# The copies and squares of the attention output's second half at the front of a head's third step

### Which function is being tuned?

```python
x = x + 0.5 * ffn(layernorm(x))
q, k, v = rmsnorm(h @ Wq), rmsnorm(h @ Wk), h @ Wv      # h = layernorm(x), per head of 128
scores = q @ k.T / sqrt(128) + alibi_bias               # causal
y = softmax(scores) @ v
x = x + rmsnorm(y) @ Wproj                              # rmsnorm over the 128 channels of a head
x = x + 0.5 * ffn(layernorm(x))
```

### What does the change do?

In the third step of each head that has a head before it (15 of the 16), ScalarE's `y_hi` moves from the end of the step to the place right behind the high part of the transposed softmax rows, ahead of two copies of q, k, v rows, one exponential and the factors of the next head's q and k. On VectorE `y_lo` moves ahead of `bias_and_min`, and `y_quads` right behind it, ahead of the sum of the next head's q and k squares (`qk_sum`). The step after the last head keeps the old places.

```diff
@@ ScalarE, body
                     if att:
                         pt_hi(i, t)
+                    if prev and att and t == 2:
+                        y_hi(i - 1, 1)
                     if nxt and t < HB:
                         qkv_row(n, 2 * t)
...
                     if nxt and att and t == 2:
                         qk_rsqrt(n, 0)
-                    if prev and t == 2:
+                    if prev and not att and t == 2:
                         y_hi(i - 1, 1)
@@ VectorE, body
+                    if prev and att and t == 2:
+                        y_lo(i - 1, 1)
                     if att and t < TB - 2:
                         bias_and_min(i, par, t + 2)
+                    if prev and att and t == 2:
+                        y_quads(i - 1, 1)
...
-                    if prev and t == 2:
+                    if prev and not att and t == 2:
                         y_lo(i - 1, 1)
                         y_quads(i - 1, 1)
```

### Where does the old version spend its time?

One profiled execution on the slowest core, in us unless ns is written; L12 is line 12 of the kernel. 1 busy time (PEld: TensorE's weight loads), 2 busy tenths in 40 slices (PEclk: granted clock), 3 DMA queues, 4 the chain that ended last, 5 costly groups with the idle time before them and its releaser, 6 DMA issues.

```text
span 741.8 us, 13684 instructions
## 1 busy us (share of the span) xinstructions
PE 690.3 (93%) x4526; PEld 634.0 (85%) x4526; DVE 522.9 (70%) x1240; ACT 456.1 (61%) x1024; POOL 249.5 (34%) x155
## 2 busy tenths in 40 slices
PE   3999986999999999999999999999999998599997
PEld 2788876889999989999998999989999987468886
DVE  7866774567685857768586776867768596876665
ACT  5434364677676776767677685867767675443332
POOL 6401005345353543445345343543545330200000
PEclk9899997999999999999999999999999999989999
DMA  6100000000100000000000000000000000100000
GB/s 192 58 1 21 1 1 21 1 22 8 30 23 8 23 7 21 22 13 21 7 21 7 21 28 7 21 7 21 7 7 0 8 1 1 46 0 1 1 29 28
DMA packets 11391, 14.22 MB, mean 19 GB/s; under 512 B 1528, under 2 KB 8792, under 8 KB 11360
## 3 DMA queue, kind: packets, MB, share of 16 engines
q1 hardware_dynamic: 11360, 13.82, 6.1%
HBM read 12.72 MB, written 1.05 MB: 19 GB/s over the span
## 4 chain that ended last, share of the span: by engine, by line
PE 68%; DVE 11%; issue 11%; ACT 9%; POOL 1%; DVEq 1%; ACTq 0%; POOLq 0%
PE ps L1159 14%; PE ps L1191 12%; PE ps L1056 11%; PE ps L1140 10%; PE ps L1104 6%; PE ps L1169 5%; PE ps L1228 4%; PE ps L1209 3%; DVE pT_lo L909 2%; DVE y_q L936 2%; ACT pT_hi L598 1%; ACT ysq L620 1%; PE ps L1092 1%; PE ps L1035 1%; ACT qkv L592 1%
## 5 line engine op out<-in xcount | busy, mean ns | idle before, releaser
L909 DVE TENSOR_TENSOR pT_lo<-ps,pT_hi 128x512 fp32r<-128x512 f32 (+1 forms) x192 | 101.4, 549 | 82.5 <-ACT pT_hi L598 82.5
L585 ACT ACTIVATE srow<-srow,neg_max 128x128 f32<-128x128 f32 (+7 forms) x128 | 99.2, 775 | 58.4 <-DVE neg_max L898 58.3
L422 POOL TENSOR_TENSOR sq<-qkv 128x1024 f32<-128x1024 f32 x32 | 60.6, 1894 | 212.8 <-ACT qkv L592 212.8
L1140 PE MATMUL ps<-kT,qT_hi 128*128 128x512 f32 (+3 forms) x384 | 111.1, 371 | 13.0 <-DVE neg_max L898 9.9
L592 ACT ACTIVATE qkv<-ps 128x384 f32<-128x384 f32 x128 | 62.5, 489 | 80.1 <-PE ps L1159 78.1
L898 DVE CUSTOM_DVE_ANT_0 srow<-ps,alibi 128x128 f32<-128x128 f32 (+7 forms) x128 | 96.3, 753 | 1.8 <-issue 1.5
L598 ACT ACTIVATE pT_hi<-ps 128x512 fp32r<-128x512 f32 (+1 forms) x192 | 86.0, 482 | 10.0 <-PE ps L1169 10.0
L1159 PE MATMUL ps<-w_hi,xT_hi 128*128 128x384 f32 x256 | 90.3, 353 | 1.4 <-DVE xT_lo L731 1.4
L1191 PE MATMUL ps<-pT_hi,v_hi 128*128 128x256 f32 x320 | 90.1, 282 | 1.5 <-DVE pT_lo L909 1.5
L1191 PE MATMUL ps<-pT_lo,v_hi 128*128 128x256 f32 x320 | 89.9, 281 | 0.0
L1191 PE MATMUL ps<-pT_hi,v_lo 128*128 128x256 f32 x320 | 89.8, 280 | 0.0
(11 more groups left out here) (152 smaller groups left out, 1716.5 us busy)
## 6 DMA issues: line engine op xcount, KB each, us to landing
raw<-w_qkv SPq DMA_DIRECT2D x16, 384.0 KB, 3.0
raw<-w_proj SPq DMA_DIRECT2D x16, 128.0 KB, 2.0
raw<-w_down SPq DMA_DIRECT2D x2, 768.0 KB, 6.7
x<-x_in SPq DMA_DIRECT2D x2, 512.0 KB, 4.0
out<-x SPq DMA_DIRECT2D x2, 512.0 KB, 2.9
srow<-w_up_a SPq DMA_DIRECT2D x1, 792.0 KB, 5.4
alibi<-w_up_b SPq DMA_DIRECT2D x1, 792.0 KB, 7.0
raw<-w_down SPq DMA_DIRECT2D x2, 24.0 KB, 6.9
```

Source lines behind the costliest of these rows:

```text
L422: pool.tensor_tensor(sq[:, :, :], qk, qk, ALU.mult).then_inc(s_sq, 1)
L585: act.activation(row, row, ACT.Exp, bias=neg_max[:, par, t:t + 1], scale=-1.0, accum_out=row_sum[:, par, t:t + 1]).then_inc(s_exp, 1)
L909: dve.tensor_tensor(pair_part(pT_lo, t, b0, nb), chunk_bank(t, c, nb), pair_part(pT_hi, t, b0, nb).bitcast(F32), ALU.subtract).then_inc(s_ ...
L1140: last = pe.matmul(scores[:, k], a[:, par, q], b[:, par, k], start=n == 0, stop=n == 2)
```

### How fast was the old version?

| what | value |
|---|---|
| time, median of 3 runs (lowest to highest) | 745.0 us (742.82 to 746.52) |
| time of the profiled execution | 743.57 us |
| its span | 741.8 us |
| TensorE busy, share of the span | 690.3 us, 93% |
| VectorE busy | 522.9 us, 70% |
| ScalarE busy | 456.1 us, 61% |
| granted TensorE clock, mean | 0.981 |
| high part of the second half, squares of it (ScalarE, each once a head) | 0.69 us, 0.59 us |
| low part, sums of its squares (VectorE, each once a head) | 0.75 us, 0.70 us |

### What was predicted before the run?

TensorE was taken to bound the attention, waiting twice a head before scores. About 0.3 us gained over 15 heads gives 4.5 us: 745.0 - 4.5 = 740.5 us, between 736.5 and 744.5 us.

### Faster or slower?

New time over old: 0.9886, so faster.

The changed kernel takes 736.06 us (median of 4 runs, 735.43 to 736.41) against 744.29 us before (4 runs, 742.82 to 746.52): a ratio of 0.9886, 95% interval 0.9858 to 0.9914. That is 8.2 us, where 4.5 us had been forecast.

What follows compares the result with a forecast made beforehand.

Steps and rivals of the forecast that it cites:

- squares and low part would fit into ScalarE's and VectorE's free time: Third step: high part and squares end near 328.75 us, low part starts near 328.85; no work added, only the order changes.
- the third step's minimum would end just in time for the next scores: Third step's minimum moves from 328.17 to about 329.5, ends near 330.35; scores at 330.45 should not wait; slack 0.1 us.
- the smaller wait in the fifth step: TensorE's smaller wait before scores, a step after the fourth step's 0.45 us wait, was to shift along unchanged.
- the sum of the next head's q and k squares, now late: VectorE's sum, ending about 332.25 us, holds ScalarE's following copy, so 2.19 us of idling buy only about 0.3 us.
- the term of 0.3 us per head: Fourth step's minimum starts near 334.05 instead of 334.34 us; TensorE gains about 0.3 us a head, 4.5 us over 15 heads.
- TensorE's wait in the fourth step as 0.45 us: The larger of TensorE's two waits a head before scores, 0.45 us, while the fourth step's minimum empties their banks.
- 738 us: Whole kernel's time if the late sum costs less and most of the 0.45 us wait in the fourth step goes.

### Why the forecast had the right mechanism and too small a gain

**The main cause.** The change saves 8.2 us because in 15 heads VectorE's minimum over the scores in the fourth step comes 0.58 us earlier after the start of the third. That minimum empties the banks for TensorE's next scores, and TensorE, the busiest engine, waited for it. Before the change VectorE idled 2.19 us for the squares of the output, made at the end of ScalarE's step, with the minimum in line behind them. TensorE's wait in the fourth step fell from 0.69 to 0.11 us, and a head from 31.96 to 31.38 us; 0.58 us times 15 is 8.7 us, and the times measured differ by 8.2 us. The cause was tried: with one useless instruction ahead of that minimum, which delayed it by 1.33 us, a head took 1.32 us more and the kernel 755.2 us. With ScalarE's half of the change alone, VectorE's order left as before, that minimum came earlier still, the kernel took 725.7 us and the wait was gone.

**What was right.** The forecast said that squares and low part would fit into ScalarE's and VectorE's free time, that the third step's minimum would end just in time for the next scores, and that the smaller wait in the fifth step would stay. The third step's minimum was to start about 2.33 us behind the step's first copy on ScalarE and did so at 2.33 us, its links each within 0.02 us, and TensorE's next scores started 3.28 us behind that copy before and after. The fifth step's wait was 0.18 us before and 0.20 us after in the rows of the matmuls (0.42 and 0.44 us in those of the weight loads). It also said that the sum of the next head's q and k squares, now late, would hold ScalarE's following copy and use up most of the 2.19 us. This held: ScalarE waited 0.42 us a head for that sum, and with only that sum moved ahead of the sums of y's squares, the kernel took 728.9 us.

**The step that failed: the term of 0.3 us per head, which measured 0.58 us.** The forecast let the 2.19 us of idling buy only 0.3 us for TensorE, since the late sum of q and k's squares would hold the copy behind it. For the third step's minimum, the sums of y's squares (0.70 us) and the sum of q and k's squares (1.22 us) it laid whole durations end to end; then came factors, copy, low part and the fourth step's minimum. On the way from the step's first copy to the fourth step's minimum that made 6.88 us; it measured 6.59 us, against 7.17 us before the change. Of the 0.29 us missed, 0.19 us had gathered by the end of the sum of q and k's squares (forecast 5.08 us behind the first copy, measured 4.89 us). The trace shows how: the sums of y's squares, 0.71 us long, were followed after 0.63 us, they themselves started 0.75 us after the minimum's start, where the forecast had 0.85 us, and 0.08 us before its last read had ended, and the sum took 1.18 us instead of 1.22 us. The other 0.10 us lie in ScalarE's factors and the copy behind them. Another 0.7 us of the distance between the 740.5 us forecast and the 736.06 us measured is the starting point: the kernel before had a median of 745.0 us in three runs and of 744.29 us in four. When the difference of two chains is 0.3 us and each has some six links, 0.05 us a link is the whole answer.

**The second size that was off: what the wait was worth.** The forecast took TensorE's wait in the fourth step as 0.45 us, the idle time in its matmul row, and so set 738 us as what would come if most of it went. That left no room for the 0.58 us that TensorE gained. The row of the weight loads had 0.68 us at the same place and 0.42 us in the next step. The heads' lengths decide for the weight loads: with ScalarE's half of the change alone, without either wait, a head takes 30.81 us, and 31.96 - 30.81 = 1.15 us, while 0.68 + 0.42 = 1.10 us; the matmul rows give 0.45 + 0.18 = 0.63 us. The Trainium skill's Perfetto Trace Analysis, in "Tensor Engine Instruction (MATMUL, LD_WEIGHTS)", says that the end of a matmul in a profile is an estimate, not a measurement. The trace agrees: matmul rows overlap (0.28 us long, 0.12 us apart), so the last one ahead of a wait hides part of it. Here the transposes' row was 0.74 us long, where the scores follow after 0.50 us when nothing holds them; the 0.24 us between are what the matmul row hid of the 0.69 us.

**What the change left lying.** VectorE's half of the change cost time: against ScalarE's half alone it is 10.3 us slower (736.1 and 725.7 us). With the squares made early, the low part had nothing to wait for at its old place either, behind the sum of q and k's squares; moved ahead of that sum, it and the sums of y's squares delayed a chain that feeds TensorE. Most of the loss is the sums of y's squares: with them alone put behind that sum the kernel took 728.9 us, which is 7.2 of the 10.3 us. The other 3.2 us stay open; a head was then only 0.05 us longer (30.86 and 30.81 us).

### What carries over to other kernels?

When an engine in order idles for a late input, look for what stands in line behind that wait and for who waits on it; moving the producer forward may be enough, and moving the consumer as well can put it ahead of something more urgent. Price a TensorE wait by the idle time of the weight loads or by the length of a whole repeat, not by the matmul rows. Add up chains by the distance between the starts of such instructions in the trace, not by their durations, when the difference sought is a few tenths of a microsecond.

### What did the runs show of the hardware that had not been expected?

This comes from the run in which a useless subtraction on VectorE put the fourth step's minimum back. The subtraction, of 128 x 512 with two inputs in SBUF, took 1.40 us in the middle heads, while GpSimd worked on a product from SBUF. In one head that product started at 336.28 us and took 1.90 us; the subtraction started at 337.33 us and ended at 338.73 us, 0.55 us after GpSimd's product. In the last head, with no GpSimd row beside it, it took 0.68 us:

```profile
L991 DVE TENSOR_TENSOR scr<-up_a x15: 681/1396/1397, 173.9 to 626.9; 128x512 f32<-128x512 f32 x15
```

The columns are the least, median and longest duration in ns. The low part of the softmax rows, a subtraction of the same size with one input in PSUM, started under the same GpSimd product (336.72 us) and took its usual 0.69 us. The Trainium skill's SBUF — State Buffer, in "SBUF: two separate sides", says that a VectorE instruction with two SBUF inputs and a GpSimd instruction that reads SBUF lock each other out, and the later waits for the whole of the earlier. The trace agrees with it: 0.85 us of the 1.40 us lie before GpSimd's end at 338.18 us. The 0.55 us behind it are 0.13 us less than the subtraction took alone, which the trace does not explain. No run here took GpSimd's product away at that place, so the lock itself was not tried.
